# Reordering the last LSTM steps among the first tiles of the score stage

## The diff under test

Two one-column sigmoids are added behind the roots of tiles 0 and 1. The tanh of the last step's cell moves from the start of turn 5 to turn 4, between high and root. In turn 4 the turn_x, copy_x and x_low of tile 1 go ahead of project, high and low. VectorE's finishes of the last two steps move from the start of turns 4 and 5 to turn 5, behind x_low of tile 2. The buffer `pr` is placed ahead of `L_lin` and `L_pos`, and leaky's wait for the last LSTM step is dropped.

```diff
+        spare_gate = sb("spare_gate", [P, 2])
...
+        pr = late_scope.sb("pr", [P, 2, EC, TB, P])
         L_lin = late_scope.sb("L_lin", [P, 2, 2 * TC])
         L_pos = late_scope.sb("L_pos", [P, 2, 2 * TC])
-        pr = late_scope.sb("pr", [P, 2, EC, TB, P])
...
-                return [(1, in_tail(lambda ts, prev: cell_tanh(ts), last)), (0, in_tail(first, last)),
+                def behind_gates(ts, prev):
+                    if ts is last[-1]:
+                        cell_tanh(ts)
+
+                def next_turn(ts, prev):
+                    if ts is not last[-1]:
+                        cell_tanh(ts)
+                return [(0, in_tail(behind_gates, last)), (1, in_tail(next_turn, last)), (0, in_tail(first, last)),
                         (0, in_tail(lambda ts, prev: other_gates(ts), last))]
...
-                return [(1, in_tail(lambda ts, prev: finish(ts), last)), (0, in_tail(first, last)),
-                        (0, in_tail(lambda ts, prev: renew(ts), last))]
+                def next_turn(ts, prev):
+                    if ts not in last[-2:]:
+                        finish(ts)
+
+                def at_end(t, s, j, at):
+                    if t == LAST_STEPS:
+                        for ts in last[-2:]:
+                            finish(ts)
+                return [(1, in_tail(next_turn, last)), (0, in_tail(first, last)),
+                        (0, in_tail(lambda ts, prev: renew(ts), last)), (0, at_end)]
...
                 def root(t, s, j, at):
                     n2.root(act, t, s)
+                    if t < 2:
+                        act.activation(spare_gate[:, t:t + 1], eps[:, :], ACT.Sigmoid)
...
-                    if t == 0:
-                        act.wait_ge(cell_lo_done, TILES)
...
+        IN_LAST_STEP = 1
+
+        def border(stage):
+            at, act_on = stage
+            return at, lambda t, *rest: act_on(t, *rest) if t == IN_LAST_STEP else None
+
+        def others(stage):
+            at, act_on = stage
+            return at, lambda t, *rest: act_on(t, *rest) if t != IN_LAST_STEP else None
...
-                in_turns(NT, [cells, project, turn_x, gather, once(19, halves[0].total, pe), once(15, halves[0].turn, pe), turn,
+                in_turns(NT, [cells, border(turn_x), project, others(turn_x), gather, once(19, halves[0].total, pe), once(15, halves[0].turn, pe), turn,
...
-                cell_tanh, first_gates, other_gates = cells_act(act)
+                last_tanh, cell_tanh, first_gates, other_gates = cells_act(act)
...
-                              apply3, high, root, copy_x, leaky, copy_s, copy_y, root3])
+                              apply3, border(copy_x), high, last_tanh, root, others(copy_x), leaky, copy_s, copy_y, root3])
...
-                finish, forget, renew = cells_dve(dve)
+                finish, forget, renew, last_finish = cells_dve(dve)
...
-                in_turns(NT, [finish, forget, once(15, halves[0].scan, dve), renew, low, once(19, halves[0].divide, dve),
+                in_turns(NT, [finish, forget, once(15, halves[0].scan, dve), renew, border(x_low), low, once(19, halves[0].divide, dve),
...
-                              once(23, halves[1].scan, dve), x_low, stats2, weigh, keep_logs])
+                              once(23, halves[1].scan, dve), others(x_low), last_finish, stats2, weigh, keep_logs])
```

## The computation

```python
x = _layernorm(x + _L0_gnn_ref(x, adj, ...))      # graph mix, two dense layers with batch norms
x = _layernorm(x + _L1_gnn_ref(x, W, adj, bias))  # diagonal, upper and lower parts of adj
x = _layernorm(x + _L2_gnn_ref(x, adj, ...))      # two graph layers, then LSTMs:
    # for p in 1..4: split the 128 rows into windows of p rows, run an LSTM over each,
    #   c = sigmoid(f) * c + sigmoid(i) * tanh(g);  h = sigmoid(o) * tanh(c)
    #   and write the last h into the window's last row
x = _layernorm(x + _L3_gnn_ref(x, ...))           # attention over 256 edges:
    # Xq = H W_lin^T, Xv = H W_val^T
    # e = sum(a * leaky_relu(Xq[src] + Xq[dst])) + log(adj[src, dst])
    # softmax over the edges of each src; Y = sum of attn * Xv[dst]; Y W_out^T
```

## The kernel as it stood

| | before |
|---|---|
| median of three runs | 628.91 us |
| the profiled execution, its span | 629.4 us, 627.7 us |
| TensorE matmul busy | 601.2 us (96%) |
| VectorE busy | 514.3 us (82%) |
| ScalarE busy | 471.2 us (75%) |
| GpSimd busy | 163.8 us (26%) |
| chain that ended last | TensorE 84%, ScalarE 7%, VectorE 5% |

### Profiler output for the unedited kernel

The page is one execution under the profiler, slowest core; times in us unless marked ns, Lnnn a source line. Parts: engine busy times, 40 slices in busy tenths (PEclk is TensorE's granted clock), DMA queues, the critical chain, the costliest instruction groups (busy, mean ns, idle before and its releaser), DMA issues.

```text
span 627.7 us, 11305 instructions
## 1 busy us (share of the span) xinstructions
PE 601.2 (96%) x3806; PEld 517.9 (83%) x3806; DVE 514.3 (82%) x1446; ACT 471.2 (75%) x869; POOL 163.8 (26%) x259
## 2 busy tenths in 40 slices
PE   6999979999999999999999999999997999999995
PEld 5884369999989986778899899887776888878894
DVE  4997878888678869999988887877889899758997
ACT  3887868999764568888788676766579999856765
POOL 3224529999763000000000000000223575300000
PEclk9999999999999999999999999999998999999998
DMA  4434012111000000000000000000000000001222
GB/s 131 139 106 125 1 34 68 52 51 35 2 2 1 1 0 2 2 0 1 2 1 1 2 0 2 1 1 1 0 2 1 4 5 14 4 14 52 69 68 85
DMA packets 32801, 16.94 MB, mean 27 GB/s; under 512 B 1980, under 2 KB 32744, under 8 KB 32744
## 3 DMA queue, kind: packets, MB, share of 16 engines
q1 hardware_dynamic: 31688, 15.69, 8.5%
q10 hardware_dynamic: 1056, 0.52, 0.3%
HBM read 11.76 MB, written 4.46 MB: 26 GB/s over the span
## 4 chain that ended last, share of the span: by engine, by line
PE 84%; ACT 7%; DVE 5%; issue 1%; SPq 1%; DMA 0%; POOL 0%; ACTq 0%; DVEq 0%
PE banks L1328 35%; PE banks L973 6%; PE banks L741 4%; PE banks L1650 3%; PE banks L608 3%; PE banks L1523 2%; PE banks L1512 2%; PE banks L1148 2%; PE banks L1673 2%; PE banks L1138 2%; PE banks L1120 2%; PE banks L954 2%; PE banks L956 2%; PE banks L955 2%; PE banks L1637 2%; PE banks L1497 2%
## 5 line engine op out<-in xcount | busy, mean ns | idle before, releaser
L1338 ACT ACTIVATE G<-banks,lstm_b 128x512 f32<-128x512 f32 (+1 forms) x252 | 153.0, 636 | 49.1 <-PE banks L1328 39.4
L1328 PE MATMUL banks<-T_hi,WT_hi 128*128 128x512 f32 (+1 forms) x252 | 94.7, 376 | 1.2 <-DVE S_lo L1385 0.6
L1328 PE MATMUL banks<-T_hi,WT_lo 128*128 128x512 f32 (+1 forms) x252 | 93.9, 372 | 0.0
L1328 PE MATMUL banks<-T_lo,WT_hi 128*128 128x512 f32 (+1 forms) x252 | 93.8, 372 | 0.0
L1460 POOL TENSOR_TENSOR hs<-T_hi,T_lo 128x512 f32<-128x512 f32 x16 | 21.4, 1342 | 260.3 <-DVE T_lo L1385 252.1
L1377 DVE TENSOR_TENSOR G<-G 128x512 f32<-128x512 f32 (+1 forms) x72 | 47.0, 652 | 16.3 <-ACT G L1344 15.0
L120 DVE BATCH_NORM_STATS2 n_st<-z 128x6 f32<-128x128 f32 x252 | 55.0, 281 | 2.2
L1328 PEld LDWEIGHTS banks<-T_hi,WT_hi 128*128 128x128 f32 x252 | 47.3, 188 | 10.9 <-ACT G L1338 1.1
L1328 PEld LDWEIGHTS banks<-T_hi,WT_lo 128*128 128x128 f32 x252 | 47.5, 188 | 8.3
L1328 PEld LDWEIGHTS banks<-T_lo,WT_hi 128*128 128x128 f32 x252 | 47.4, 188 | 7.2
L1328 PE MATMUL banks<-S_hi,WT_hi 128*128 128x512 f32 (+1 forms) x144 | 51.9, 361 | 0.0
(11 more groups left out here) (256 smaller groups left out, 1572.8 us busy)
## 6 DMA issues: line engine op xcount, KB each, us to landing
xs_c<-in_x_dram SPq DMA_DIRECT2D x16, 256.0 KB, 2.7
out_dram<-os_ SPq DMA_DIRECT2D x15, 256.0 KB, 2.3
xs_a<-in_x_dram SPq DMA_DIRECT2D x14, 256.0 KB, 2.8
Wn<-in_L_gnn_Wih_dram SPq DMA_DIRECT2D x4, 256.0 KB, 4.2
score_rows<-sT SPq DMA_DIRECT2D x64, 4.0 KB
Wn<-in_L_gnn_Whh_dram SPq DMA_DIRECT2D x3, 256.0 KB, 4.7
xs_a<-in_x_dram ACTq DMA_DIRECT2D x2, 256.0 KB, 3.9
eT<-score_rows SPq DMA_DIRECT2D x2, 128.0 KB, 1.9
```

Of the source, the lines that this page charges most:

```text
L1328: ins = pe.matmul(cols(ts.banks[g], ts), w, h, start=(i == 0), stop=(i == len(parts) - 1))
L1338: act.activation(cols(G[:, ts.slot, g, :], ts), cols(ts.banks[g], ts), ACT.Tanh if g == G_ else ACT.Sigmoid, bias=lstm_b[:, 4 * ts.pi + g: ...
```

## Expected

ScalarE and VectorE nearly full around the change, TensorE setting the pace from project(3); a 3 us gain at project(1), mostly given back, leaving only slack of 0.3 to 1 us: 628.2 us, range 626.0 to 630.0.

## Measured

The kernel needs nearly the same time, 0.30% more.

| | before | changed |
|---|---|---|
| median, 13 runs each | 628.32 us (627.71 to 630.61) | 631.03 us (629.25 to 632.94) |
| ratio | | 1.0030, 95% interval 1.0017 to 1.0044 |
| the profiled execution, its span | 629.4 us, 627.7 us | 630.27 us, 628.6 us |

The change made the kernel slower by 0.3%. The profile of the changed kernel shows 0.9 us of it between the first square-root load of the last steps and the end of the span; its engines' busy times and ScalarE's timeline show that loads did go.

A forecast was written before the change was run, and what follows sets the result against it.

The forecast's parts named there:

- Fewer table loads, an earlier tile 1: Last LSTM steps: two 1.28 us ScalarE loads saved; TensorE's project(1) near 479.6 us instead of 482.60, a visible 3 us gain.
- The gain is given back because VectorE's work is only moved: Both finishes, about 2 us each, land after tile 2's low part, giving back most of the 3 us gain.
- VectorE reaches tile 3's low part within half a microsecond of before: After the moved finishes, VectorE gets to tile 3's low part at about 492.9 us, within half a microsecond of before.
- The forecast's half microsecond of slack: At tile 3, TensorE's projection started about 0.6 us behind VectorE's low part; only this slack, 0.3 to 1 us, was gainable.
- The rival the prediction gave, TensorE's clock staying low: One long TensorE wait becomes several short; low clock delays the steady stretch, about 631.5 us; slower by over 0.3% given 0.15.

The follow-up runs named there:

- the repeat: The changed kernel run once more, unaltered, for a second profile and time beside the kernel before: 630.25 us, ratio 1.0022 (1.0010 to 1.0035).

## Looking back

### Why the prediction was wrong

The forecast was 628.2 us, in a range from 626.0 to 630.0, most likely within 0.3% of before; the kernel took 631.03 us against 628.32 (ratio 1.0030, 1.0017 to 1.0044).

**Main cause.** VectorE reached the low part of tile 3 1.50 us later than before, measured from ScalarE's first square-root table load in this stretch (30.01 against 28.51 us), and TensorE, which had about 0.5 us to spare there, started the projection of tile 3 1.02 us later; 0.9 us of this is left at the end of the span. Two profiles of the changed kernel agree to 0.02 us on both starts. The order on VectorE is what makes it: both finishes of the last LSTM steps stand behind the low part of tile 2, and VectorE idles 1.36 us shortly before. With one of the two put into that idle time and all else kept, the projection of tile 3 started 2.46 us earlier and the kernel took 626.91 us, 0.9971 of the time of the kernel before beside it (628.56). The 0.9 us is what these profiles explain of the 2.7 us by which the medians differ; the rest is taken up below.

**Fewer table loads, an earlier tile 1: right, and more loads went than forecast.** The forecast saved two loads of 1.28 us by the sigmoids; four went, the other two because the last tanh no longer stands between two roots, and ScalarE was busy 466.3 us instead of 471.2. The projection of tile 1 was forecast for 479.6 and came at 479.44 instead of 482.60. What a load costs is told by the trace: the one-column sigmoid starts 0.02 us behind the end of its 1.28 us load (465.35 and 466.65). The Trainium skill's page "ScalarE: Activation LUTs", section "What ACT_TABLE_LOAD costs", gives about 1283 ns for the load, which agrees, and about 1380 ns more for a drain, which no row here shows.

**The gain is given back because VectorE's work is only moved: right in kind.** VectorE was forecast to wait near 1 us for the root of tile 2, with that root a quarter of a microsecond earlier than before. The wait measured 1.36 us and the root came 0.13 us earlier.

**The step that failed: VectorE reaches tile 3's low part within half a microsecond of before.** It was 1.50 us. The term that was mis-sized is the two finishes. They were priced at about 2 us each, less 0.3 us where GpSimd's sum is not beside the product, so at about 3.4 us together; from the start of the first to the statistics behind the second they took 4.85 us. I had kept GpSimd's sum apart and forgotten that the low part of tile 2 stands right behind the shift that lets GpSimd's norm of tile 3 start, and that its next sum follows. With GpSimd held back until the finishes were done, the pair took 3.58 us and the low part of tile 3 came 0.20 us later than before: the step would have held. That did not save any time, since the held-back norm then kept TensorE waiting (631.08 us).

The rows give the same. In the kernel before, VectorE's way from the root of tile 2 has these:

```profile
481.38 0.18 DVE L140 RECIPROCAL n_rs<-n_sd 128x4 f32<-128x4 f32 x1 [0.32 <-ACT n_sd L130]
...
481.85 0.69 DVE L1586 TENSOR_TENSOR WT_lo<-banks,WT_hi 128x512 fp32r<-128x512 f32 x1
...
486.49 1.28 DVE L1591 TENSOR_TENSOR T_lo<-banks,T_hi 128x512 fp32r<-128x512 f32 x2
```

From that reciprocal to the low part of tile 3 it took 10.87 us before and 12.50 after. Two finishes of 4.85 us stand there instead of one of 2.11 (484.38 to 486.49), the low part of tile 1 (0.61) has gone, and the other rows are 0.50 us shorter by subtraction. The reciprocal itself came only 0.13 us earlier: what VectorE no longer did ahead of it became waiting, 1.36 us instead of 0.32.

The forecast's half microsecond of slack was sized right: the low part of tile 3 started 1.22 us ahead of its projection before, and 0.74 us ahead where the projection waited for it, so 0.48 us could be lost, and three times as much was used up. But the forecast's 492.9 us for that low part does not fit its own half microsecond if it is a start, for the row before started at 492.25; 492.93 is where that row ended.

**The rival the prediction gave, TensorE's clock staying low, with 631.5 us:** near in time, but not the cause in the profile. From 482 to 488 us the granted clock was 0.72, against 0.52 in the kernel before, so it was not lower there. With extra matmuls in TensorE's waits it was 1.00, yet the projection of tile 3 stood at the same 30.75 us and the end of the span within 0.05 us. A low clock does cost where TensorE itself is late: with the finishes back in their old places the clock was 0.50 from 492 to 494 us, and the way from the projection of tile 2 to that of tile 3 took 6.05 us instead of 4.46.

**What stays open.** The medians differ by 2.7 us (those of a repeat by 1.7, with an interval from 0.6 to 2.2), the profiles behind the load by 0.9. Each run's mean granted clock, split afterwards at 0.994, tells part of this. Among the runs of the repeat at 0.994 or more the medians are 629.45 us after and 628.32 before, and among those below it 630.72 and 629.75, so in either group the change costs about 1 us, as in the profiles. Runs below 0.994 were 10 of 13 in the first measurement of the changed kernel and 5 of 11 in the repeat, against 7 of 18 and 8 of 27 of the kernel before in the later measurements. Where in those runs the clock was low, and whether the change makes them more frequent, the runs do not show. Nor is the start of the stretch settled: the load came 1.0 us apart in two profiles of the same changed kernel, whose granted clock at 86 to 88 us was 0.50 and 1.00, but in the kernel before it came as late as in the first of them (463.74 us) with that clock at 1.00.

### What to carry to other kernels

When work is moved off one tile's path on an engine that works in order, ask which tile it lands on and sum that engine's rows up to there, waits included; here an earlier start on another engine, 3.16 us for the projection of tile 1, was worth nothing past that point. The best place for moved work is a wait that the engine has anyway: here 1.79 us of finish in a wait of 1.36 us was worth 2.5 us at tile 3, also because the finish left behind, alone beside GpSimd's norm, took 2.05 us where the pair had taken 4.85. And look at what the neighbour engine is released to do just then, since two engines that slow each other down make moved work longer than its row in the old trace. A difference of a few tenths of a per cent is best read in profiles from an instruction just ahead of the change: in two profiles of one kernel here that instruction itself started 1.0 us apart.

### What the runs showed of the hardware

In the finishes a cast of 128x512 on VectorE took 0.43 us alone and 0.49 to 0.57 beside GpSimd, and a subtraction of two SBUF tiles 0.69 alone and 1.63 when GpSimd's sum had started 0.34 us earlier; GpSimd's own norm of four blocks went from 1.75 to 3.40 us. The Trainium skill's page "SBUF — State Buffer", section "Who interferes with whom", says that a VectorE instruction with two SBUF inputs contends with a GpSimd instruction that reads SBUF, over a shared port pair that is an exclusive lock, and that issue order decides which of the two waits. The subtraction's 1.63 us agrees: GpSimd's sum had started first, and the subtraction ended 0.53 us behind the sum's end at 489.92.

TensorE's granted clock fell to half (1.2 of 2.4 GHz) behind waits, one of 3.68 us in the kernel before and two of 0.55 and 1.22 us in the changed one, and the same 128x256 matmul took 0.41 us there against 0.28 at full clock. Where VectorE set the pace the low clock cost nothing that shows (the projection of tile 3 started 30.75 us behind the same load with the clock at 0.72 or at 1.00 in a stretch of 6 us ahead of it), and where TensorE was behind it cost about 1.6 us (6.05 against 4.46 from the projection of tile 2 to that of tile 3).
